# Causal mask moved from TensorE to VectorE, zero matmuls in the first turns, and new orders of the work

**Trace summary.** How to read it: one execution, slowest core, us unless ns; L and a number is a source line. 1 busy time by engine, 2 the same in 40 slices (tenths; PEclk the granted TensorE clock), 3 DMA queues, 4 the chain that set the end, 5 groups by cost and what they waited for, 6 DMA issues and landing times.

```text
span 693.7 us, 13382 instructions
## 1 busy us (share of the span) xinstructions
PE 647.0 (93%) x4432; PEld 574.0 (83%) x4432; DVE 581.3 (84%) x1892; ACT 434.3 (63%) x922; POOL 321.0 (46%) x857
## 2 busy tenths in 40 slices
PE   2677789999999999999999999999999999999994
PEld 2566669898989989898989989898989989887874
DVE  1575788898999989898998989898998989888672
ACT  2425475576857677676857677676857677565621
POOL 1335552464463545555454545555554535523311
PEclk9978999999999999999999999999999999999997
DMA  6000000001010000101010000101010000000001
GB/s 235 16 0 17 0 17 1 17 1 32 1 32 1 18 16 1 32 1 31 1 32 1 25 8 1 32 1 31 2 32 1 16 1 7 11 0 16 16 1 30
DMA packets 18692, 12.79 MB, mean 18 GB/s; under 512 B 704, under 2 KB 18240, under 8 KB 18368
## 3 DMA queue, kind: packets, MB, share of 16 engines
q1 hardware_dynamic: 18624, 11.95, 5.5%
HBM read 7.75 MB, written 4.19 MB: 17 GB/s over the span
## 4 chain that ended last, share of the span: by engine, by line
PE 84%; DVE 7%; ACT 4%; POOL 2%; issue 1%; DMA 1%; SPq 0%; ACTq 0%; POOLq 0%; DVEq 0%
PE bank L579 17%; PE bank L358 10%; PE bank L359 10%; PE bank L360 10%; PE bank L367 9%; PE bank L474 3%; PE bank L437 2%; PE bank L499 2%; PE bank L462 2%; PE bank L447 2%; PE bank L507 2%; PE bank L418 2%; PE bank L545 2%; PE bank L526 1%; PE bank L532 1%
## 5 line engine op out<-in xcount | busy, mean ns | idle before, releaser
L579 PE MATMUL bank<-whole,hid 128*128 128x128 f32 x1152 | 152.4, 276 | 0.3 <-DVE hid L1399 0.2
L579 PEld LDWEIGHTS bank<-whole,hid 128*128 128x128 f32 x1152 | 143.3, 192 | 5.5 <-issue 1.0
L940 ACT ACTIVATE silu<-bank 128x512 f32<-128x512 f32 x144 | 86.0, 597 | 77.9 <-PE bank L360 76.3
L358 PE MATMUL bank<-x3T_hi,w_hi 128*128 128x512 f32 x288 | 125.5, 436 | 0.5 <-POOL x3T_lo L1718 0.5
L359 PE MATMUL bank<-x3T_lo,w_hi 128*128 128x512 f32 x288 | 114.0, 396 | 0.0
L360 PE MATMUL bank<-x3T_hi,w_lo 128*128 128x512 f32 x288 | 113.7, 395 | 0.0
L1389 DVE TENSOR_TENSOR gu<-silu,bank 128x512 f32<-128x512 f32 x128 | 87.4, 682 | 16.2 <-PE bank L360 13.3
L1399 DVE TENSOR_TENSOR hid<-gu,bank 128x512 f32<-128x512 f32 x128 | 86.4, 675 | 2.7 <-PE bank L579 0.7
L1678 POOL TENSOR_TENSOR moment<-stats 128x4 f32<-128x4 f32 x192 | 33.7, 209 | 88.1 <-DVE stats L1200 58.6
L1664 POOL TENSOR_TENSOR qk<-rope_c,rope_s 128x512 f32<-128x512 f32 x32 | 41.5, 1306 | 63.6 <-DVE rope_s L1162 63.6
L1678 POOL TENSOR_TENSOR rstd<-moment,whole 128x4 f32<-128x4 f32 x64 | 65.3, 1020 | 5.0
(11 more groups left out here) (211 smaller groups left out, 1591.0 us busy)
## 6 DMA issues: line engine op xcount, KB each, us to landing
x_in<-x SPq DMA_DIRECT2D x16, 256.0 KB, 2.7
out<-x SPq DMA_DIRECT2D x16, 256.0 KB, 2.2
whole<-w_whole SPq DMA_DIRECT2D x1, 1198.5 KB, 5.7
w_raw<-w SPq DMA_DIRECT2D x1, 1152.0 KB
w_raw<-w SPq DMA_DIRECT2D x1, 546.0 KB, 6.8
whole<-w_whole SPq DMA_DIRECT2D x16, 32.0 KB
whole<-w_whole SPq DMA_DIRECT2D x1, 64.0 KB
```

Of the source, the lines that this page charges most:

```text
L358: mm(out, wh, mh, start=True, stop=False)
L579: last = mm(tile(YB, t), tile(hid[:, c % 2], t), whole[:, a:a + P], start=c == 0 and t == 0, stop=c == CHUNKS and t == TILES - 1)
L940: fn(silu[:, c % 2], GB[:], ACT.Silu).then_inc(a_silu.sem, 1)
```

**Old kernel.**

| | before |
|---|---|
| time, median of 3 runs | 695.49 us (695.19 to 696.72) |
| time of the profiled execution | 695.52 us |
| its span | 693.7 us |
| TensorE matmuls busy | 647.0 us (93%) |
| VectorE busy | 581.3 us (84%) |
| ScalarE busy | 434.3 us (63%) |
| GpSimd busy | 321.0 us (46%) |
| TensorE busy from 10 to 100 us | 65.2 of 90 us |
| TensorE busy from 670 to 694 us | 14.5 of 24 us, granted clock 0.85 |

**Task.**

```python
x = layernorm(x + mala_attn_with_conv_and_gate(x))            # stage a: linear attention, 8 heads
x = layernorm(x + base(x) + top1_low_rank_experts(x))         # stage b
x = layernorm(x + causal_attn(x))                             # stage c
x = layernorm(x + moe(x))                                     # stages r and d: 16 experts, top 4 in 2 of 4 groups

def causal_attn(x):                                           # T = 256, the scale 1/sqrt(128)
    q, k, v = split(x @ W + b, 3)
    weights = (q @ k.T) * scale
    logits = where(tril(ones(T, T)) == 0, -9e15, weights)
    return softmax(logits) @ v
```

**Patch.**

1. The mask. The bf16 tiles and the two mask matmuls of each sequence are gone. VectorE reads the scores from PSUM and a mask of 384 columns in fp32 from SBUF, writes minus their sum to a new buffer neg_s in SBUF, and takes the minimum of each row in the same instruction; ScalarE's exponential reads neg_s with scale -1 in place of PSUM. GpSimd's two small operations on the maximum change sign with it.
2. Zeros. TensorE multiplies a buffer of zeros (128 x 128 by 128 x 256, fp32) into the bank YB, which has no other use until the first d_down. There are 6 ahead of the wait for the constants, 3 more in the setup and 27 in first_turns.
3. Orders. The lists of the stage functions of TensorE, ScalarE, VectorE and GpSimd are new, in the first turns, in the repeated turn, and in the last turns. The same functions are called as before.

The diff, with the lists cut to TensorE's of the first turns and the beginning of its repeated turn:

```diff
         ident = const("ident")
-        ident_b = sb("ident_b", [P, P], BF16)
-        causal_b = sb("causal_b", [P, P], BF16)
+        mask = sb("mask", [P, 3 * P])
+        spare = sb("spare", [P, 3 * P])
+        neg_s = sb("neg_s", [P, SEQS, 3 * P])
...
+            def warm():
+                mm(YB[:, 0:SEQ], spare[:, 0:P], spare[:, P:3 * P], start=True, stop=True)
+
+            pe.wait_ge(setup_w.sem, 1)
+            for _ in range(6):
+                warm()
             pe.wait_ge(k_in.sem, 16)
             pe.wait_ge(setup_v.sem, 1)
             mm(A0[0:PROJ, 0:4], const("ones", PROJ)[:, 0:PROJ], sim_sq[:], start=True, stop=True).then_inc(setup_p.sem, 1)
+            warm()
+            warm()
             pe.wait_ge(setup_v.sem, 7)
             mm(A1[:, 0:4], const("wp", PROJ), sim_s[:], start=True, stop=True)
             mm(B0[:, 0:4], const("bprep", PROJ), sim_s[:], start=True, stop=True).then_inc(setup_p.sem, 1)
+            warm()
             pe.wait_ge(setup_v.sem, 13)
             pe.wait_ge(setup_a.sem, 3)
 
@@ -513,11 +530,9 @@
                     q0, q1 = tile(cqT, 2 * s), tile(cqT, 2 * s + 1)
                     k0, k1 = tile(xT[2], 2 * s), tile(xT[2], 2 * s + 1)
...
 
-                    mm(b[:, 0:P], ident_b[:], causal_b[:], start=True, stop=False)
-                    mm(b[:, 0:P], q0, k0, start=False, stop=True)
+                    mm(b[:, 0:P], q0, k0, start=True, stop=True)
                     mm(b[:, P:2 * P], q1, k0, start=True, stop=True)
-                    mm(b[:, 2 * P:3 * P], ident_b[:], causal_b[:], start=True, stop=False)
-                    mm(b[:, 2 * P:3 * P], q1, k1, start=False, stop=True).then_inc(p_s.sem, 1)
+                    mm(b[:, 2 * P:3 * P], q1, k1, start=True, stop=True).then_inc(p_s.sem, 1)
 
...
                 if d: d_hidden(i - 3, 1 - odd, 0)
+                if early(i): warm()
                 if c: c_scores(i - 2)
+                if first_turn(i): fold_keys()
+                if d: d_cT(i - 3)
                 if a: a_vT_(i)
-                if d: d_cT(i - 3)
                 if d: d_hidden(i - 3, 1 - odd, 1)
                 if c: c_pT(i - 2)
                 if a: a_qk(i)
                 if d: d_down(i - 3, 0)
                 if b: b_xT(i - 1)
                 if c: c_av(i - 2)
+                if a: a_g_(i)
                 if a: a_v_(i)
                 if b: b_small(i - 1)
+                if a: a_qT_(i)
                 if d: d_hidden(i - 3, 1 - odd, 2)
-                if a: a_g_(i)
+                if a: a_kv(i)
                 if d: d_hidden(i - 3, 1 - odd, 3)
-                if a: a_qT_(i)
-                if a: a_kv(i)
+                if d: d_down(i - 3, 1)
                 if d: d_hidden(i - 3, 1 - odd, 4)
-                if d: d_down(i - 3, 1)
+                if c: r_xT(i - 2, odd)
                 if a: a_num_(i)
                 if d: d_down(i - 3, 2)
-                if c: r_xT(i - 2, odd)
                 if d: d_hidden(i - 3, 1 - odd, 5)
+                if early(i): warm()
+                if early(i): warm()
+                if d: d_down(i - 3, 3)
+                if b: b_dnT(i - 1)
                 if c: r_gate(i - 2)
-                if b: b_dnT(i - 1)
...
             def first_turns():
+                warm()
                 a_xT_(0, 0, 0)
+                warm()
+                warm()
+                warm()
                 a_vT_(0)
                 a_qk(0)
+                warm()
                 a_g_(0)
                 a_v_(0)
                 a_qT_(0)
                 a_kv(0)
                 a_num_(0)
-                fold_keys()
                 a_aT(0)
+                warm()
+                warm()
+                warm()
                 a_xT_(1, 1, 0)
                 a_out(0)
                 a_vT_(1)
+                fold_keys()
                 a_qk(1)
                 b_xT(0)
                 b_small(0)
+                a_v_(1)
                 a_g_(1)
-                a_v_(1)
+                warm()
                 a_qT_(1)
+                warm()
                 a_kv(1)
+                warm()
                 b_dnT(0)
+                warm()
                 b_up(0)
                 a_num_(1)
                 a_aT(1)
+                warm()
+                warm()
                 a_xT_(2, 0, 1)
                 c_xT(0)
                 a_out(1)
@@ -659,55 +697,68 @@
                 c_value(0, 1)
                 c_scores(0)
                 a_qk(2)
+                warm()
+                warm()
                 c_pT(0)
                 c_av(0)
-                a_v_(2)
                 b_xT(1)
                 a_g_(2)
+                warm()
+                b_small(1)
+                a_v_(2)
                 a_qT_(2)
-                b_small(1)
                 a_kv(2)
                 a_num_(2)
+                warm()
...
-                        fn(prob[:, s, a:a + w], b[:, a:a + w], ACT.Exp, bias=neg_max[:, t:t + 1],
+                        fn(prob[:, s, a:a + w], neg_s[:, s, a:a + w], ACT.Exp, scale=-1.0, bias=neg_max[:, t:t + 1],
                            accum_out=row_sum[:, t:t + 1]).then_inc(a_exp.sem, 1)
...
+            nc.vector.memset(spare[:], 0.0).then_inc(setup_w.sem, 1)
...
-            nc.vector.tensor_copy(ident_b[:], ident).then_inc(setup_v.sem, 1)
-            nc.vector.tensor_copy(causal_b[:], const("causal")).then_inc(setup_v.sem, 1)
+            nc.vector.memset(mask[:, P:2 * P], 0.0).then_inc(setup_v.sem, 1)
+            nc.vector.tensor_copy(mask[:].rearrange("p (a d) -> p a d", d=P)[:, 0:3:2], const("causal").unsqueeze(1).broadcast_to([P, 2, P])).then_inc(setup_v.sem, 1)
...
                     for i, (a, w) in enumerate(((0, P), (P, 2 * P))):
-                        red(top_s[:, 2 * s + i:2 * s + i + 1], b[:, a:a + w], AX.X, ALU.max).then_inc(v_max.sem, 1)
+                        nc.vector.tensor_tensor_reduce(neg_s[:, s, a:a + w], b[:, a:a + w], mask[:, a:a + w], -1.0, LARGE,
+                                                       ALU.add, ALU.min, top_s[:, 2 * s + i:2 * s + i + 1]).then_inc(v_max.sem, 1)
...
-                    tt(top_l[:, pair], top_s[:, pair], row, ALU.add).then_inc(g_max.sem, 1)
+                    tt(top_l[:, pair], row, top_s[:, pair], ALU.subtract).then_inc(g_max.sem, 1)
                     pool.wait_ge(g_max.sem, g_max.at(n, 2 * s + 1))
                     tt(neg_max[:, pair], row, top_l[:, pair], ALU.subtract).then_inc(g_max.sem, 1)
```

More of the change, by code:

```diff
@@ L47 @@
 CVW = P + 1
+LARGE = 3.0e38
 LOGITS = PROJ + len(RANKS)
@@ L105, in second, with early @@
     return isinstance(i, int) and i == 1
+def early(i):
+    return isinstance(i, int) and i < 3
 def first_turn(i):
@@ L661, in first_turns @@
                 a_qk(2)
+                warm()
+                warm()
                 c_pT(0)
                 c_av(0)
-                a_v_(2)
                 b_xT(1)
                 a_g_(2)
+                warm()
+                b_small(1)
+                a_v_(2)
                 a_qT_(2)
-                b_small(1)
                 a_kv(2)
                 a_num_(2)
+                warm()
+                warm()
                 r_xT(0, 0)
+                warm()
+                warm()
+                a_aT(2)
                 r_gate(0)
+                warm()
+                warm()
                 b_dnT(1)
-                a_aT(2)
                 b_up(1)
+                d_hidden(0, 0, 0)
+                warm()
+                a_out(2)
                 a_xT_(3, 1, 1)
-                d_hidden(0, 0, 0)
-                a_out(2)
+                warm()
+                warm()
                 d_hidden(0, 0, 1)
+                warm()
+                a_vT_(3)
                 c_xT(1)
-                a_vT_(3)
                 a_qk(3)
+                d_cT(0)
                 c_project(1)
                 c_value(1, 0)
+                a_g_(3)
                 c_value(1, 1)
@@ L687, in first_turns @@
                 a_v_(3)
-                d_cT(0)
-                a_g_(3)
+                d_down(0, 0)
+                a_qT_(3)
                 c_pT(1)
+                d_hidden(0, 0, 2)
                 b_xT(2)
                 c_av(1)
-                d_hidden(0, 0, 2)
-                d_down(0, 0)
+                d_hidden(0, 0, 3)
+                b_small(2)
                 a_kv(3)
-                b_small(2)
-                d_hidden(0, 0, 3)
                 d_down(0, 1)
-                a_qT_(3)
-                r_xT(1, 1)
                 d_hidden(0, 0, 4)
                 d_down(0, 2)
+                d_hidden(0, 0, 5)
+                r_xT(1, 1)
                 a_num_(3)
                 d_down(0, 3)
+                d_down(0, 4)
                 r_gate(1)
                 b_dnT(2)
-                d_hidden(0, 0, 5)
                 a_aT(3)
                 b_up(2)
-                d_down(0, 4)
                 d_hidden(0, 0, 6)
@@ L726, in last_turns @@
                 c_scores(14)
+                d_hidden(13, 1, 1)
```

(209 more changed lines are left out.)

21 lines of the change are left out of this document (11 added, 10 removed).

**After the run.** The edit saved 1.7% of the run time.

The changed kernel takes 684.56 us (median of 4 runs, 683.51 to 685.72) where the kernel before takes 696.11 us (695.19 to 696.93) beside it: 0.9827 of it, 95% interval 0.9808 to 0.9847, or 11.5 us less. The span of the profiled execution falls from 693.7 to 681.7 us, 12.0 us.

A forecast was written before the change was run, and what follows sets the result against it. It took TensorE as the limit in the steady part and engine-to-engine chains at the start: 695.5 - 3.8 (mask) - 3 (start clock) + 1 = 689.7 us, orders netting nothing. It predicted 689.5 us, range 685.0 to 694.0.

The forecast's parts named there:

- both terms: Mask matmuls removed, nearly all in the saturated part, saving 3.8 us; low clock at the start, saving some 3 us.
- the sum for the start: From 40 to 60 us, full clock saves 5 us, some 3 on the chain; zeros delay data by about 1 us.
- 1 us of delay by the zeros: At the start, zero matmuls not over when data arrive delay it, about 1 us together.
- 1 us of loss and as much of gain: New orders: steady order may cost 1 us; better orders at the ends may return as much.
- The 1 us of loss in the steady order: Repeated turns: one more change from fp32 to split matmuls, and other waits, may cost 1 us.
- the way to slower: Fused add and minimum over twice 353 ns, TensorE held back 0.5 us in 16 blocks, zeros 2 us: 698 us; slower 0.08.

**Why the prediction was wrong.**

The forecast was 689.5 us with a range from 685.0 to 694.0; 684.56 was measured. The direction was right, and so was it that the mask and the low clock at the start can be turned into time. The sizes of both terms were too small, above all that of the start, and the new orders, put at nothing, had a share.

**The main cause of the measured outcome** is the start. Of the 12.0 us that the span lost, 7.2 lie ahead of the fifth turn (132.1 us before, 124.9 after), 3.1 in the eleven repeated turns and 1.7 behind them. Ahead of the fifth turn the zeros and the new orders together hold TensorE at 2.4 GHz from 6.6 us on; before, the mean granted clock of the first 135 us was 0.92 of that. Neither does it alone. With the zeros taken out of the changed kernel the mean clock was 0.87, the fifth turn started at 135.3 us, and the kernel took 0.9946 of before's time instead of 0.9827. With the old orders put back but mask and zeros kept, the clock was 0.96, the fifth turn started at 131.6 us, and the kernel took 0.9906.

**The step that failed** is the sum for the start, "of the 5 us saved some 3 should lie on the chain", less 1 us of delay by the zeros, with nothing for the orders: 2 us where 7.2 were measured. Of these the mask matmuls make some 0.7 at most, twice 0.37, since the scores of two blocks lie ahead of the fifth turn. The term was mis-sized in three ways.

- It priced only the stretch from 40 to 60 us, where the clock was 0.67. The clock was also below 1.00 from 20 to 40 and from 60 to 80 us (0.95 each), from 80 to 100 us (0.91), and at the very beginning, where the step of a 512-column matmul at 15.22 us was 0.43 us against 0.23 later. The price per microsecond at the lower level was about right: 3 us for 20 us at 0.67, which is 13 us at 1.2 GHz, makes 0.23. Over 27 executions of the kernel before, a straight line of span against time at 1.2 GHz (twice the missing share of the mean clock, times the span) has a slope of 0.24; over the ten of the changed kernel without zeros it is 0.30, from 687.8 us at a mean clock of 0.980 to 693.5 us at 0.969. Over the first 135 us a mean clock of 0.92 is 21.6 us at the lower level, or 5.2 of the 7.2 us by the first slope, as an estimate. Without the zeros it is 0.87, 35 us, or 10.5 us by the second, and the fifth turn started 10.4 us later than in the changed kernel. The slopes are of executions that differ by chance in both, so they show that time and low clock go together, at this price; the zeros, taken out, show the cause.
- The zeros were to cost 1 us by delay. With the new orders they cost nothing that can be seen: the line of the kernel without zeros, drawn on from its 28 to 47 us of low clock down to the 9 us of the changed kernel, gives about 682.3 us, and the changed kernel's four spans are 681.7 to 683.9 us. In the old orders their delay was not measured.
- The orders were put at 1 us of loss and as much of gain, which is nothing. They are worth 5.5 us once mask and zeros are there, and cost 3.3 us alone. Two parts were seen in the traces. In the old orders with mask and zeros, GpSimd held the low half of x3, which the first matmuls of the feed-forward part (d_hidden) need, behind the gate of another block, and was idle for 5.8 us; TensorE waited 1.9 us for it, and about 1 us behind the wait the clock fell: a 512-column matmul then stepped by 0.43 us instead of 0.23. In the changed kernel that half is done first, and those matmuls begin 4.7 us earlier. And the last turns, from the start of the sixteenth to the end, took 134.8 us in the old orders with the new mask, with the clock at 0.91 from 630 to 650 us, and 132.3 us in the new ones, at 1.00. The 1 us of loss in the steady order was an estimate without a row behind it. The new repeated turn took 0.15 us more with the old mask (39.03 against 38.88), which is 2.4 us over sixteen turns, and next to nothing with the new mask (38.55 against 38.52).

The Trainium skill, "TensorE: Matmul & The Clock Gate", in "What's actually happening", says that the throttled state is the default and that activity releases it. The trace agrees: without zeros the first 512-column matmuls of real work step at half rate (0.43 us at 15.2 us), with them at full rate (0.23 us at 14.8 us), and the zeros themselves began at the lower level.

**The mask** was forecast to save 0.24 us a block, 3.8 us in all, by the steps of the mask matmuls themselves. The scores of a block went from 1.71 to 1.34 us, 0.37 us. With the mask moved alone, the repeated turn fell by 0.36 us, which makes 5.8 us over 16 blocks. The part that was missed is that an fp32 score matmul behind a bf16 mask matmul, to which it adds, mostly took 0.27 to 0.28 us to the next start, and one without a mask matmul 0.22 us. The steps of the four mask matmuls were 0.23 us of the 0.37; the rest is this. Whether the change of type or the adding does it was not run. As a whole kernel the mask alone brought only 0.9933, some 4.7 us; in its profiled execution the clock fell once more in the last turns (0.91 from 630 to 650 us).

**What held:** VectorE's fused add and minimum costs what the maximum did (355 against 353 ns), so the way to slower by VectorE stayed shut. TensorE stayed saturated in the steady part (419.6 of 420 us), and there a removed step went into the time one for one. One slip does not touch the forecast: the way to slower adds up to 698.7 us by its own terms (689.7, 8 for VectorE, 1 more for the zeros), not 698.

What stays open is which of the many moves in the lists brings which share of the orders' 5.5 us; only the one at the first d_hidden was followed from engine to engine, and none was moved alone. Whether the orders pay with the zeros but without the mask was not run.

**What to carry to other kernels.**

Zeros that hold the clock and an order that shortens waits are to be judged together: an order that looks better may idle TensorE at the wrong moment and lose by the clock what it gains (1.0048 alone, 0.8% of gain with the zeros). Price a low clock over every stretch where the steps show it, the last turns included, and not only in the worst window. The spread of repeated runs helps: their mean clock and span give an estimate of the price per microsecond (0.24 and 0.30 us here). For a matmul that is to be removed from a saturated stream, take the step of the whole group with and without it, since the matmul behind it can take longer too (0.27 against 0.22 us here).

**What was not expected of the hardware.**

- The clock column of the windows shows 1.00 for the first 20 us of the kernel before, while the 512-column matmul at 15.22 us steps by 0.43 us, and that at 19.43 us by 0.24. The steps tell the clock where the column does not.
- An fp32 score matmul that added to a bf16 mask matmul right before it stepped by 0.27 us, one without it by 0.22.
- Multiplying zeros between the real work kept the mean granted clock of the first 135 us at 1.00 in the new orders, where without them it was 0.87. In the old orders the same 36 zero matmuls reached only 0.96.
- The kernel before spreads from 692.4 to 698.2 us of span on one chip, with its mean clock from 0.984 to 0.970.
